# Block 1's degree step behind piece 18, block 0's root behind mirror 6, the last stores re-ordered, and Newton's step for d on GpSimd

## The chip, the cores and the metric

The kernel runs on one core of one Trainium2 chip. The metric is the device time of one execution in microseconds (us). Before the change the median of 3 runs is 475.28 us (474.3 to 478.28).

## The reference

For each of 8 graphs (batches) there are node features x (2048 x 64, float32) and a weighted adjacency matrix W (2048 x 2048, float32). One matrix A is shared by all of them. Cut to what matters:

```
Ws  = 0.5 * (W + W^T)
A   = sigmoid(U @ U^T)                 # U: 2048 x 16
K   = Ws * A
deg = max(K.sum(-1), 1e-12)
d   = rsqrt(deg)
y   = w_scale * (K * d[:, None] * d[None, :]) @ x
out = layernorm(x + y, axis=-1)        # mean and variance over 64 channels
```

K is symmetric, so only its upper triangle has to be formed, and its lower triangle is the transpose of the upper one. The scale d is applied to x before the product (xs = x * d) and to y after it (dw).

## The kernel before

**Tiles and stages.** The 2048 rows are 16 row tiles of 128, in 4 blocks I = 0..3 of 4 tiles (S = 4). Of row tile t the upper triangle holds 16 - t column tiles; where it is over 1024 wide it is cut in two. That gives 24 pieces p = 0..23 a batch (tiles 0 to 7 two pieces each, 8 to 15 one each); blocks end with pieces 7, 15, 19 and 23. For each piece SP loads adj into K and the packed transpose into a ring L; VectorE (DVE) does `sum_piece` (K += L, L309) and `times_a` (K *= A, with the row sums into `part`, L316). TensorE (PE) transposes tiles of K (L247); ScalarE (ACT) writes them back as the lower triangle (`mirror`, L472) and takes their row sums. Those row sums together give deg.

**Degree step.** `scale_step(b, I, k)`, k = 0..6, runs on DVE: k = 0 reduces `part` (L338) and waits for the block's last diagonal mirror (`k_low`), k = 1 makes deg (L341); ACT takes the square root (`root_of_deg`, L484); k = 2 takes the reciprocal (L322), and k = 3 to 5 do one step of Newton's method (L325, L328, L331), which gives d; k = 6 scales x into xs (L353). PE's products for block I (L260) wait for xs.

**The order of DVE is written out by hand.** For each piece p it does `extra(b, p, 0)`, sum of piece p + 1, times_a of piece p, `extra(b, p, 1)`. `SCALE_AT` gives for each block the place of k = 0: it lies in `extra(.., p0, 1)`, and k goes up by one at each half step. Block 0 starts at (0, 10) and block 1 at (0, 16); blocks 2 and 3 are done in the next batch, at pieces 0 and 3. `residual(b - 1)` (L361: xz = y * dw + xz, 16 tiles) stands at the end of `extra(b, 16, 1)`, behind whatever `SCALE_AT` has put there, and waits for PE's transposed y (`y_ready`, L270). In the last batch the steps of blocks 2 and 3 follow the last piece with no piece work between them.

**The order of ACT.** Mirrors in the order of CHUNKS; `root_of_deg(b, 0)` after mirror n = 7 of block 0, `root_of_deg(b, 1)` after mirror n = 5 of block 1; between them the normalisation of batch b - 2 one tile at a time (L501) and its store; `drain_y` (L479) copies y out of PSUM, half m at a time.

**The order of PE.** STAGES interleaves transposes of block I with products of the block before it. In the stage of block 1 come y's transpose m = 0, products, y's transpose m = 1, then block 1's diagonal transposes. The first product of block 0 with m = 1 waits for `yT_ready`.

**The order of SP.** Its loads stand in one queue, K piece and then ring piece; the K load waits until the products of the batch before are through with that row (`product_done`), the ring load until the sum that frees its place is done (`sum_done`).

**The end.** After the last batch: DVE does batch 6's deviation steps, normalises its 16 tiles (L366) and raises `norm_done`; then for each half h `last_residual(h)` and `finish(h)`. ACT issues batch 6's store (it waits for `norm_done`), then drains y (h = 0), squares (L515), root (L529), normalises 8 tiles (L522), and the same for h = 1 with 4 tiles while DVE does 4.

Of the kernel before, what the change touches and what calls it, by code (L numbers as in the profile page):

```python
# [5 lines left out]
def graph_conv_norm(nc: bass.Bass, x: bass.AP, adj: bass.AP, adj_t: bass.AP, u_t: bass.AP, w_scale: bass.AP,  # L6
# [6 lines left out]
    ALU = mybir.AluOpType  # L13
# [74 lines left out]
    CHAIN = [("scale", I, k) for I in range(S) for k in range(7)]  # L88
    SCALE_AT = {0: (0, 10), 1: (0, 16), 2: (1, 0), 3: (1, 3)}
    RESIDUAL_AT = 16  # L90
# [10 lines left out]
    with ctx:  # L101
# [70 lines left out]
        x_in = [sem("x_in_even"), sem("x_in_odd")]  # L172
        out_done = [sem("out_done_even"), sem("out_done_odd")]
        zeros = sem("zeros")
        ident_ready = sem("ident_ready")
# [6 lines left out]
        k_low = sem("k_low")  # L182
        deg_step = sem("deg_step")
        deg_ready = sem("deg_ready")
# [21 lines left out]
        @block.sync  # L206
        def _(sp):
            sp.dma_start(UT, u_t).then_inc(u_in, 16)
            for b in range(B):
                for p, (t, _, c0, c1) in enumerate(PIECES):  # L210
                    I, r = t // S, t % S
                    g = b * NP + p
                    if b:

                        sp.wait_ge(product_done, turn_at(b - 1, I, r, 1) + 1)
                    sp.dma_start(row_piece(p), packed(adj, b, p)).then_inc(piece_in[p], 16)
                    if RING_FREE[g]:
                        sp.wait_ge(sum_done, RING_FREE[g])
                    sp.dma_start(ring_piece(g), packed(adj_t, b, p)).then_inc(piece_in[p], 16)
            for done, count, first, end in ((act_last_done, 1, 0, NT // 2), (last_done, 1, NT // 2, 3 * NT // 4),  # L220
                                            (act_last_done, 2, 3 * NT // 4, NT)):
                sp.wait_ge(done, count)
                sp.dma_start(out[B - 1, :, first * C:end * C],
                             xz[:, (B - 1) % 3, first:end, :].rearrange("p t c -> p (t c)")).then_inc(
                                 out_done[(B - 1) % 2], 16)
            for b in (B - 2, B - 1):
                sp.wait_ge(out_done[b % 2], 16 * (b // 2 + 1) + 32 * (b == B - 1))

        @block.tensor
        def _(pe):  # L230
# [64 lines left out]
            for n, (I, r, m) in enumerate(LAST_TURNS):  # L295
                product(B - 1, I, r, m)
                if n == 2 * S + 1:
                    transpose_y(B - 1, 0)
# [3 lines left out]
        def _(dve):  # L302
# [30 lines left out]
            def scale_step(b, I, k):  # L333
                cols, at = slice(I * S, (I + 1) * S), 5 * (S * b + I)
                if k == 0:
                    dve.wait_ge(k_up, b * NP + BLOCK_PIECES[I])
                    dve.wait_ge(k_low, chunk_at(b, I, I, S - 1) + 1)
                    nc.vector.reduce_sum(deg2[:, cols], part[:, cols, :], AX.X).then_inc(deg_step, 1)  # L338
                elif k == 1:
                    dve.wait_ge(deg_step, at + 1)  # L340
                    nc.vector.tensor_scalar(deg[:, cols], deg2[:, cols], 0.5, EPS_DEG, ALU.mult,  # L341
                                            ALU.max).then_inc(deg_ready, 1)
                elif k < 6:
                    if k == 2:
                        dve.wait_ge(root_ready, S * b + I + 1)
                    rsqrt_step(k - 2, 0, deg[:, cols], root[:, cols], d[:, cols], cols, deg_step, deg_step, at + 1)
                else:
                    dve.wait_ge(deg_step, at + 5)
                    if I == 0:
# [53 lines left out]
            def finish(h):  # L403
# [7 lines left out]
                dve.wait_ge(rstd_ready, n + 1)  # L411
                nc.vector.tensor_tensor(shift[:, cols], nmean[:, cols], rstd[:, cols], ALU.mult).then_inc(shift_ready, 1)
                if h:
                    for t in range(NT // 2, 3 * NT // 4):
                        last = normalise_tile(B - 1, t)
                    last.then_inc(last_done, 1)

# [43 lines left out]
        def _(act):  # L461
# [56 lines left out]

            def last_normalise(h, first, end):
                act.wait_ge(shift_ready, B - 1 + h)  # L520
                for t in range(first, end):
# [24 lines left out]
            for b in range(B):  # L546
# [3 lines left out]
                for n, (J, c) in enumerate(CHUNKS[0]):  # L550
# [3 lines left out]
                    if b >= 2:  # L554
                        normalise(b - 2, CHUNK_BASE[0] + n)
                    if n == 7:
                        root_of_deg(b, 0)
# [3 lines left out]
                for n, (J, c) in enumerate(CHUNKS[1]):  # L561
                    mirror(b, 1, J, c)
                    if b >= 2:
                        normalise(b - 2, CHUNK_BASE[1] + n)
                    if n == 5:
                        root_of_deg(b, 1)
# [20 lines left out]
            root_of_var(B - 2)  # L587
            store(B - 2)
            drain_y(B - 1, 0)
            last_squares(0)  # L590
            last_root(0)
            last_normalise(0, 0, NT // 2)
            drain_y(B - 1, 1)
            last_squares(1)
            last_root(1)
            last_normalise(1, 3 * NT // 4, NT)

        @block.gpsimd
        def _(pool):
            nc.gpsimd.memset(ident[:, :], 0.0).then_inc(zeros, 1)  # L600
            pool.wait_ge(zeros, 1)
            nc.gpsimd.affine_select(out=ident[:, :], in_=ident[:, :], compare_op=ALU.not_equal, fill=1.0, base=0,
                                    pattern=[[-1, P]], channel_multiplier=1).then_inc(ident_ready, 1)


# [45 lines left out]
```

## Time and profile before

| What | Value |
|---|---|
| median of 3 runs | 475.28 us (474.3 to 478.28) |
| the profiled execution's own time | 475.88 us |
| its span (first to last instruction) | 473.5 us |
| DVE busy | 397.8 us, 84% |
| PE busy | 390.8 us, 83% |
| ACT busy | 267.6 us, 57% |
| POOL (GpSimd) busy | 0.7 us, 6 instructions |
| mean DMA rate over the span | 322 GB/s |

A share of busy time is a mean over the whole span: no engine is above 84%, so what sets the time is read from waits and from the order of events within one batch. A row of the timeline gives the start in us from the span's start, the duration, engine, line, operation, tiles, a count, and in brackets the engine's idle time before it with what ended that idle time. On DVE an instruction starts in the records some 0.1 us before the one ahead of it has ended, so steps are taken from start to start.

### The profile page before, as it was taken

How to read it: one execution, taken by the hardware profiler on the slowest of the kernel's cores; microseconds unless marked ns; L12 is line 12 of the kernel's file. 1: busy time of each engine (PE TensorE's matmuls, PEld its weight loads, DVE VectorE, ACT ScalarE, POOL GpSimd, SP SyncE). 2: the span in 40 equal slices, each digit the busy share in tenths (PEclk: the TensorE clock that was granted, in tenths of full speed). 3: DMA queues.
4: the chain of work that ended last, by engine and by line, in shares of the span. 5: the costliest groups of instructions: out<-in, count | busy, mean ns of one | idle time of the engine just before them, and what ended most of it. 6: DMA issues, size and time to landing. Idle time of an engine off the chain costs nothing.

```text
span 473.5 us, 7548 instructions
## 1 busy us (share of the span) xinstructions
PE 390.8 (83%) x2128; PEld 194.1 (41%) x2128; DVE 397.8 (84%) x1148; ACT 267.6 (57%) x1039; POOL 0.7 (0%) x6
## 2 busy tenths in 40 slices
PE   3945988999698878988798878988798879988870
PEld 2943533554154433553244433553244433553220
DVE  1888999989977999979987999879987999875433
ACT  2956531653557654873557654873557654873544
POOL 0000000000000000000000000000000000000000
PEclk9999999999989999999899999999899998999976
DMA  7999999979999699979999799979999799950011
GB/s 274 410 400 400 395 359 405 400 284 322 406 399 331 255 357 403 400 254 350 397 399 385 259 358 405 397 253 344 400 398 388 261 347 404 399 196 1 0 45 44
DMA packets 58215, 152.54 MB, mean 322 GB/s; under 512 B 6592, under 2 KB 12992, under 8 KB 58048
## 3 DMA queue, kind: packets, MB, share of 16 engines
q1 hardware_dynamic: 55872, 144.20, 80.8%
q10 hardware_dynamic: 2304, 7.87, 4.4%
q8 instruction: 18, 0.29, 0.2%
q14 instruction: 21, 0.17, 0.1%
HBM read 147.85 MB, written 4.19 MB: 321 GB/s over the span
## 4 chain that ended last, share of the span: by engine, by line
DVE 44%; PE 34%; DMA 7%; ACT 7%; issue 6%; SPq 1%; ACTq 0%; DVEq 0%
PE acc L260 19%; DVE K L316 17%; DVE K L309 15%; PE psM L247 12%; DMA L<-in_adj_t_dram 7%; DVE xz L361 6%; ACT K L472 3%; PE psY L270 2%; DVE xs L353 2%; ACT psY L515 1%; ACT psY L489 1%; ACT xz L501 1%; DVE nwt L325 1%; DVE xz L366 1%; ACT xz L522 1%
## 5 line engine op out<-in xcount | busy, mean ns | idle before, releaser
L260 PE MATMUL acc<-K,xs 128*64 128x512 f32 x640 | 185.5, 609 | 11.9 <-issue 9.8
L309 DVE TENSOR_TENSOR K<-K,L 128x1024 f32<-128x1024 f32 (+4 forms) x192 | 173.8, 908 | 8.5 <-DMA L<-in_adj_t_dram 8.0
L316 DVE SCALAR_TENSOR_TENSOR K<-K,A 128x1024 f32<-128x1024 f32 (+4 forms) x192 | 173.6, 907 | 0.0
L260 PE MATMUL acc<-low,xs 128*64 128x512 f32 x384 | 128.0, 637 | 29.5 <-DVE xs L353 29.5
L472 ACT ACTIVATE low<-psM 128x512 f32<-128x512 f32 x192 | 112.6, 595 | 62.4 <-PE psM L247 62.2
L247 PE MATMUL psM<-ident,K 128*128 128x128 f32 x960 | 125.6, 281 | 18.6 <-DVE K L316 17.1
L247 PEld LDWEIGHTS psM<-ident,K 128*128 128x128 f32 x960 | 105.8, 142 | 81.9 <-issue 51.8
L472 ACT ACTIVATE K<-psM 128x128 f32<-128x128 f32 (+2 forms) x96 | 35.8, 381 | 91.1 <-PE psM L247 91.0
L260 PEld LDWEIGHTS acc<-K,xs 128*64 128x64 f32 x640 | 48.4, 137 | 71.3 <-issue 68.4
L260 PEld LDWEIGHTS acc<-low,xs 128*64 128x64 f32 x384 | 33.1, 144 | 93.4 <-issue 55.4
L501 ACT ACTIVATE xz<-xz,shift,rstd 128x64 f32<-128x64 f32 x96 | 41.6, 433 | 0.0
L472 ACT ACTIVATION_READ_ACCUMULATOR low<-psM 128x1 f32 x192 | 38.9, 203 | 0.0
L489 ACT ACTIVATE psY<-xz,nmean 128x64 f32<-128x64 f32 x112 | 34.1, 304 | 0.0
L361 DVE SCALAR_TENSOR_TENSOR xz<-psY,dw,xz 128x64 f32<-128x64 f32 x128 | 26.9, 281 | 6.3 <-PE psY L270 6.3
L338 DVE TENSOR_REDUCE deg<-part 128x4 f32<-128x24 f32 x32 | 5.5, 173 | 23.7 <-ACT K L472 23.6
L489 ACT ACTIVATION_READ_ACCUMULATOR psY<-xz,nmean 128x1 f32 x112 | 21.4, 191 | 0.0
L472 ACT ACTIVATION_READ_ACCUMULATOR K<-psM 128x1 f32 x96 | 19.3, 201 | 0.0
L322 DVE RECIPROCAL inv<-root 128x4 f32<-128x4 f32 x32 | 5.6, 176 | 13.3 <-ACT root L484 13.3
L236 PE MATMUL acc<-low 16*128 16x512 f32 (+1 forms) x20 | 10.2, 1004 | 7.5 <-DMA low<-in_u_t_dram 7.5
L316 DVE DVE_READ_ACCUMULATOR K<-K,A 128x1 f32 x192 | 15.8, 82 | 0.0
L353 DVE TENSOR_TENSOR xs<-xz,d 128x256 f32<-128x256 f32 x32 | 13.4, 420 | 0.1
L484 ACT ACTIVATE root<-deg 128x4 f32<-128x4 f32 x32 | 6.5, 204 | 10.9 <-DVE deg L341 8.4
(45 smaller groups left out, 154.2 us busy)
## 6 DMA issues: line engine op xcount, KB each, us to landing
K<-in_adj_dram SPq DMA_DIRECT2D x40, 448.0 KB, 6.5
L<-in_adj_t_dram SPq DMA_DIRECT2D x40, 448.0 KB, 5.9
K<-in_adj_dram SPq DMA_DIRECT2D x32, 512.0 KB, 6.1
L<-in_adj_t_dram SPq DMA_DIRECT2D x32, 512.0 KB, 5.5
K<-in_adj_dram SPq DMA_DIRECT2D x40, 384.0 KB, 7.6
L<-in_adj_t_dram SPq DMA_DIRECT2D x40, 384.0 KB, 7.5
K<-in_adj_dram SPq DMA_DIRECT2D x40, 320.0 KB, 7.8
L<-in_adj_t_dram SPq DMA_DIRECT2D x40, 320.0 KB, 8.1
```

The source lines that it names most:

```text
L236: nc.tensor.matmul(outer_bank[k % NB][:, 0:n], UT[32 * g:32 * g + R, t * P:(t + 1) * P], UT[32 * g:32 * g + R, q0:q0 + n], start=True, sto ...
L247: last = nc.tensor.transpose(psM[:, g % S, r * P:(r + 1) * P], moving(I, J, r)[:, c * P:(c + 1) * P], ident[:, :])
L260: last = nc.tensor.matmul(acc[h * C:(h + 1) * C, m * SQ:(m + 1) * SQ], xs[:, I * S + r, :], moving(I, 2 * m + h, r), start=(I == 0 and r = ...
L270: last = nc.tensor.transpose(psY[:, m * SQ + q * P:m * SQ + (q + 1) * P], yT[m][:, q * P:(q + 1) * P], ident[:, :])
L309: nc.vector.tensor_tensor(row_piece(p), row_piece(p), ring_piece(b * NP + p), ALU.add).then_inc(sum_done, 1)
L316: nc.vector.scalar_tensor_tensor(row_piece(p), row_piece(p), 1.0, a_piece(p), ALU.mult, ALU.mult, accum_out=part[:, t, k:k + 1]).then_inc( ...
L353: nc.vector.tensor_tensor(xs[:, cols, :], xz[:, b % 3, cols, :], d[:, cols].unsqueeze(2).to_broadcast([P, S, C]), ALU.mult).then_inc(xs_re ...
L361: return nc.vector.scalar_tensor_tensor(z, y_tile(t), dw[:, t:t + 1], z, ALU.mult, ALU.add, accum_out=zsum[:, t:t + 1])
L472: nc.scalar.activation(to, psM[:, g % S, 0:n * P], ACT.Copy, accum_out=part[:, J * S + c, 2 + I:3 + I]).then_inc(k_low, 1)
L484: nc.scalar.activation(root[:, cols], deg[:, cols], ACT.Sqrt).then_inc(root_ready, 1)
L489: last = nc.scalar.activation(psY[:, t * C:(t + 1) * C], xz[:, b % 3, t, :], ACT.Square, bias=nmean[:, t:t + 1], accum_out=zsq[:, t:t + 1])
L501: last = nc.scalar.activation(xz[:, b % 3, t, :], xz[:, b % 3, t, :], ACT.Identity, bias=shift[:, t:t + 1], scale=rstd[:, t:t + 1])
```

## The change

- `SCALE_AT`: block 1's k = 0 goes from (0, 16) to (0, 18), so its reduce stands behind the residual and behind times_a of piece 18, and its xs behind times_a of piece 21 (before: 19).
- ACT: block 0's root after mirror n = 5 (before 7); block 1's root after mirror n = 8 of its block (before 5).
- Newton's step for d leaves DVE (k = 3, 4, 5 are empty now) and is done on GpSimd in four plain operations, each waiting for the one before: r*r, times deg, times -0.5 plus 1.5, times r. DVE's xs waits for `d_ready`. The step for the layer norm stays on DVE.
- The end: batch 6's store moves from ACT's queue to SP's; half 0 of batch 7 is normalised by DVE (8 tiles, and no shift for that half) and not by ACT; PE's transpose of y (m = 0) goes two products later (index 11 for 9). SP's last stores wait for other counts.

```diff
-    SCALE_AT = {0: (0, 10), 1: (0, 16), 2: (1, 0), 3: (1, 3)}
+    SCALE_AT = {0: (0, 10), 1: (0, 18), 2: (1, 0), 3: (1, 3)}
...
+            sp.wait_ge(norm_done, B - 1)
+            sp.dma_start(out[B - 2], xz[:, (B - 2) % 3, :, :].rearrange("p t c -> p (t c)")).then_inc(last_out, 16)
-            for done, count, first, end in ((act_last_done, 1, 0, NT // 2), (last_done, 1, NT // 2, 3 * NT // 4),
-                                            (act_last_done, 2, 3 * NT // 4, NT)):
+            for done, count, first, end in ((last_done, 1, 0, NT // 2), (last_done, 2, NT // 2, 3 * NT // 4),
+                                            (act_last_done, 1, 3 * NT // 4, NT)):
...
-                if n == 2 * S + 1:
+                if n == 2 * S + 3:
                     transpose_y(B - 1, 0)
...
-                elif k < 6:
-                    if k == 2:
-                        dve.wait_ge(root_ready, S * b + I + 1)
-                    rsqrt_step(k - 2, 0, deg[:, cols], root[:, cols], d[:, cols], cols, deg_step, deg_step, at + 1)
-                else:
-                    dve.wait_ge(deg_step, at + 5)
+                elif k == 2:
+                    dve.wait_ge(root_ready, S * b + I + 1)
+                    nc.vector.reciprocal(inv[:, 0, cols], root[:, cols]).then_inc(inv_ready, 1)
+                elif k == 6:
+                    dve.wait_ge(d_ready, S * b + I + 1)
...
-                nc.vector.tensor_tensor(shift[:, cols], nmean[:, cols], rstd[:, cols], ALU.mult).then_inc(shift_ready, 1)
                 if h:
-                    for t in range(NT // 2, 3 * NT // 4):
-                        last = normalise_tile(B - 1, t)
-                    last.then_inc(last_done, 1)
+                    nc.vector.tensor_tensor(shift[:, cols], nmean[:, cols], rstd[:, cols],
+                                            ALU.mult).then_inc(shift_ready, 1)
+                for t in range(NT // 2, 3 * NT // 4) if h else range(NT // 2):
+                    last = normalise_tile(B - 1, t)
+                last.then_inc(last_done, 1)
...
-                    if n == 7:
+                    if n == 5:
                         root_of_deg(b, 0)
...
-                    if n == 5:
+                    if n == 8:
                         root_of_deg(b, 1)
...
             root_of_var(B - 2)
-            store(B - 2)
             drain_y(B - 1, 0)
             last_squares(0)
             last_root(0)
-            last_normalise(0, 0, NT // 2)
             drain_y(B - 1, 1)
             last_squares(1)
             last_root(1)
-            last_normalise(1, 3 * NT // 4, NT)
+            last_normalise(3 * NT // 4, NT)
...
+            for n in range(B * S):
+
+                cols, at = slice(n % S * S, (n % S + 1) * S), 3 * n
+                r, w = inv[:, 0, cols], nwt[:, 0, cols]
+                pool.wait_ge(inv_ready, n + 1)
+                nc.gpsimd.tensor_tensor(w, r, r, ALU.mult).then_inc(d_step, 1)
+                pool.wait_ge(d_step, at + 1)
+                nc.gpsimd.tensor_tensor(w, w, deg[:, cols], ALU.mult).then_inc(d_step, 1)
+                pool.wait_ge(d_step, at + 2)
+                nc.gpsimd.tensor_scalar(w, w, -0.5, 1.5, ALU.mult, ALU.add).then_inc(d_step, 1)
+                pool.wait_ge(d_step, at + 3)
+                nc.gpsimd.tensor_tensor(d[:, cols], w, r, ALU.mult).then_inc(d_ready, 1)
```

## Rows read from the trace of the kernel before

**Rows 1.** Waits of the whole span: who waited for whom, total us, times, longest.
```profile
DVE deg L338 <- ACT K L472: 23.6, 8, 3.8
...
DVE inv L322 <- ACT root L484: 13.3, 11, 3.6
```
**Rows 2.** Timeline of PE: batch starts, y's transpose, the waits for xs.
```profile
79.06 0.87 PE L247 MATMUL psM<-ident,K 128*128 128x128 f32 x6 [1.88 <-DVE K L316]
...
345.11 0.88 PE L247 MATMUL psM<-ident,K 128*128 128x128 f32 x6 [0.62 <-DVE K L316]
...
363.33 0.66 PE L270 MATMUL psY<-ident,xs 128*128 128x128 f32 x4
...
375.63 0.64 PE L260 MATMUL acc<-low,xs 128*64 128x512 f32 x1 [1.60 <-DVE xs L353]
...
389.36 5.35 PE L260 MATMUL acc<-low,xs 128*64 128x512 f32 x16 [2.83 <-DVE xs L353]
...
398.41 0.87 PE L247 MATMUL psM<-ident,K 128*128 128x128 f32 x6 [0.26 <-DVE K L316]
```
**Rows 3.** Timeline of DVE about the residual, batch 1 and batch 6.
```profile
98.09 0.18 DVE L338 TENSOR_REDUCE deg<-part 128x4 f32<-128x24 f32 x1 [1.54 <-ACT K L472]
...
361.81 1.22 DVE L316 SCALAR_TENSOR_TENSOR K<-K,A 128x1024 f32<-128x1024 f32 x1
...
366.09 0.18 DVE L338 TENSOR_REDUCE deg<-part 128x4 f32<-128x24 f32 x1 [3.06 <-ACT K L472]
366.21 0.28 DVE L361 SCALAR_TENSOR_TENSOR xz<-psY,dw,xz 128x64 f32<-128x64 f32 x1
```
**Rows 4.** Timeline of DVE, block 1's reciprocal and Newton step.
```profile
371.64 0.17 DVE L322 RECIPROCAL inv<-root 128x4 f32<-128x4 f32 x1
...
371.93 0.82 DVE L309 TENSOR_TENSOR K<-K,L 128x640 f32<-128x640 f32 x1
...
373.54 0.16 DVE L328 SCALAR_TENSOR_TENSOR nwt<-nwt,deg 128x4 f32<-128x4 f32 x1
...
373.82 0.68 DVE L309 TENSOR_TENSOR K<-K,L 128x512 f32<-128x512 f32 x1
```
**Rows 5.** Timeline of DVE, block 1's xs, block 2's reciprocal, block 3's reduce.
```profile
375.16 0.42 DVE L353 TENSOR_TENSOR xs<-xz,d 128x256 f32<-128x256 f32 x1
...
377.39 0.28 DVE L309 TENSOR_TENSOR K<-K,L 128x128 f32<-128x128 f32 x1
...
384.13 0.18 DVE L322 RECIPROCAL inv<-root 128x4 f32<-128x4 f32 x1
...
389.22 0.17 DVE L338 TENSOR_REDUCE deg<-part 128x4 f32<-128x24 f32 x1
```
**Rows 6.** Timeline of ACT: block 2's root, block 3's last diagonal mirror.
```profile
382.02 0.20 ACT L484 ACTIVATE root<-deg 128x4 f32<-128x4 f32 x1
...
386.64 0.49 ACT L472 ACTIVATE K<-psM 128x384 f32<-128x384 f32 x1
```
**Rows 7.** Timeline of POOL, its only instruction that waits for another of its own.
```profile
1.17 0.29 POOL L602 TENSOR_SCALAR_AFFINE_SELECT ident<-ident 128x128 f32<-128x128 f32 x1 [0.23 <-POOL ident L600]
```
**Rows 8.** Timeline of the end, DVE and then ACT.
```profile
447.31 3.66 DVE L366 TENSOR_SCALAR xz<-xz,nmean,rstd 128x64 f32<-128x64 f32 x16
...
453.24 0.28 DVE L361 SCALAR_TENSOR_TENSOR xz<-psY,dw,xz 128x64 f32<-128x64 f32 x1 [2.27 <-PE psY L270]
...
463.46 0.28 DVE L361 SCALAR_TENSOR_TENSOR xz<-psY,dw,xz 128x64 f32<-128x64 f32 x1 [4.01 <-PE psY L270]
...
451.45 0.59 ACT L479 COPY yT<-acc 128x512 f32<-128x512 f32 x1 [5.08 <-DVE xz L366]
...
459.48 2.76 ACT L522 ACTIVATE xz<-xz,shift,rstd 128x64 f32<-128x64 f32 x8 [1.07 <-DVE shift L412]
```
**Rows 9.** DMA totals: stretch 331 to 359, then 345.1 to 398.4.
```profile
DMA packets 4051, 11.12 MB, mean 397 GB/s; under 512 B 448, under 2 KB 448, under 8 KB 4050
...
DMA packets 7210, 18.95 MB, mean 355 GB/s; under 512 B 802, under 2 KB 1570, under 8 KB 7205
```

More of the change, by code:

```diff
@@ L173, in graph_conv_norm @@
         out_done = [sem("out_done_even"), sem("out_done_odd")]
+        last_out = sem("last_out")
         zeros = sem("zeros")
@@ L182, in graph_conv_norm @@
         k_low = sem("k_low")
-        deg_step = sem("deg_step")
+        deg2_ready = sem("deg2_ready")
+        inv_ready = sem("inv_ready")
+        d_step = sem("d_step")
+        d_ready = sem("d_ready")
         deg_ready = sem("deg_ready")
@@ L224, in _ @@
                              xz[:, (B - 1) % 3, first:end, :].rearrange("p t c -> p (t c)")).then_inc(
-                                 out_done[(B - 1) % 2], 16)
-            for b in (B - 2, B - 1):
-                sp.wait_ge(out_done[b % 2], 16 * (b // 2 + 1) + 32 * (b == B - 1))
+                                 last_out, 16)
+            for b in (B - 4, B - 3):
+                sp.wait_ge(out_done[b % 2], 16 * (b // 2 + 1))
+            sp.wait_ge(last_out, 64)
         @block.tensor
@@ L333, in scale_step @@
             def scale_step(b, I, k):
-                cols, at = slice(I * S, (I + 1) * S), 5 * (S * b + I)
+                cols = slice(I * S, (I + 1) * S)
                 if k == 0:
@@ L337, in scale_step @@
                     dve.wait_ge(k_low, chunk_at(b, I, I, S - 1) + 1)
-                    nc.vector.reduce_sum(deg2[:, cols], part[:, cols, :], AX.X).then_inc(deg_step, 1)
+                    nc.vector.reduce_sum(deg2[:, cols], part[:, cols, :], AX.X).then_inc(deg2_ready, 1)
                 elif k == 1:
-                    dve.wait_ge(deg_step, at + 1)
+                    dve.wait_ge(deg2_ready, S * b + I + 1)
                     nc.vector.tensor_scalar(deg[:, cols], deg2[:, cols], 0.5, EPS_DEG, ALU.mult,
                                             ALU.max).then_inc(deg_ready, 1)
-                elif k < 6:
-                    if k == 2:
-                        dve.wait_ge(root_ready, S * b + I + 1)
-                    rsqrt_step(k - 2, 0, deg[:, cols], root[:, cols], d[:, cols], cols, deg_step, deg_step, at + 1)
-                else:
-                    dve.wait_ge(deg_step, at + 5)
+                elif k == 2:
[3 more added lines that the diff above has]
+                    dve.wait_ge(d_ready, S * b + I + 1)
                     if I == 0:
@@ L517, in last_squares, with last_normalise @@
                 last.then_inc(zsq_ready, 1)
-            def last_normalise(h, first, end):
-                act.wait_ge(shift_ready, B - 1 + h)
+            def last_normalise(first, end):
+                act.wait_ge(shift_ready, B - 1)
                 for t in range(first, end):
```

## The prediction, made before the result was known

> **What bounds the kernel now.** I read the waits of the whole span first. DVE waits 23.6 us in 8 places for ACT's last diagonal mirror before a degree reduce, and 13.3 us for roots [rows 1]. Then I read one batch, from block 0's transposes at 345.11 to the same point at 398.41, in the timelines of PE, DVE and ACT [rows 2]. The period is 53.30 us; from 79.06 to 398.41 there are six, 53.2 us each. The loop that sets it: DVE's last times_a of block 0 releases PE (idle 0.62 and 0.26 us ahead of it); PE works and at 363.33 + 0.66 = 363.99 has y's second transpose ready. DVE has ended times_a of piece 16 at 361.81 + 1.22 = 363.03, but the next in its order is block 1's reduce, which waits 3.06 us, till 366.09. Only then comes the residual, at 366.21, though its own y was ready at 363.99 [rows 2, 3]. From there DVE works nearly without a gap to the next 398.4. So a period is PE's path to 363.99, a detour of 2.2 us for the reduce, and DVE's work after it. The reader is to see that the wait for the mirrors is on the loop, the 2.83 us that PE waits for xs [rows 2] is not: PE is held there by DVE.
>
> **The parts, one by one** (as times of this batch; the loop's own terms in us a period).
>
> *Block 1's reduce behind piece 18.* The residual now waits for y alone and starts at 363.99 + 0.04 = 364.03 for 366.21: -2.18. The reduce itself (366.09 to 366.21, [rows 3]) is paid later: +0.12. By then the mirrors it waits for, done at 366.09, are past, for piece 18 comes after the residual. Net -2.06. In batch 1 the wait was 1.54 [rows 3], half of the others', so about -1.4 there; batch 0 has no residual.
>
> *Newton's step off DVE.* From reciprocal to the next sum took 371.93 - 371.64 = 0.29; with the reciprocal alone I take 0.10, as it overlaps like its neighbours: -0.19. The other two operations took 373.82 - 373.54 = 0.28 [rows 4]. Together -0.47 a block. Blocks 1, 2 and 3 lie on DVE's part of the loop: -1.4. Block 0's lies ahead of the residual, where DVE now waits for y: it gives nothing, and neither does the earlier root of block 0, whose wait (part of the 13.3 us, [rows 1]) also lies there. DVE then arrives some 1.4 us sooner and waits about 2.4 us. On ACT the root now stands ahead of mirrors 6 and 7. If it had to wait there for deg, those mirrors would be late, and through drain_y so would y's transpose; but deg is ready then, so I cost it at nothing.
>
> *Block 1's root behind mirror 8.* It passes three mirrors and the issue of a store. deg comes about 2 us later than before against the residual, so a root at the old place would hold the mirrors queued behind it on ACT; at the new one it meets a deg that is ready. I cost it at nothing; if the reciprocal had to wait, PE's turn would be late, as below.
>
> *What the later xs costs PE.* xs of block 1 now comes behind four more piece operations (sums 21 and 22, times_a 20 and 21). Today they run from the end of the xs step, 375.16 + 0.34 = 375.50, to 377.39: +1.89 [rows 5]. Against that -2.06 and -0.47: it starts at 374.5 for 375.16, and PE's products at 375.0 for 375.63, 0.65 earlier [rows 2]. All that hangs on PE in this stretch moves by 0.65 only, while DVE moves by 2.5 and more. Two of its waits come close. Block 2's root ends at 382.22 - 0.65 = 381.57 [rows 6]; its reciprocal is wanted at 384.13 - 2.06 - 0.47 = 381.6: no wait. Block 3's reduce is wanted at 389.22 - 2.06 - 0.94 = 386.2 [rows 5]; its last mirror ends, with its accumulator read, at about 387.2 - 0.65 = 386.55 [rows 6]: **+0.4**. PE's wait for block 2's xs falls from 2.83 to about 0.4, so PE isn't late at the next block 0.
>
> *GpSimd's four operations.* None like them is in the trace. The nearest row is a dependent instruction of POOL that took 0.29 after an idle 0.23, so 0.52 a step and 2.1 for four, an upper bound as it works on 128 columns for 4; the lower bound is DVE's own step of about 0.2, 0.8 for four [rows 4, 7]. I take 1.5, between them. The cover from reciprocal to xs is two sums and two times_a, 1.9 us for block 1 now (its smallest pieces), about 4 us for blocks 2 and 3: it fits. If the cover were gone, as in the last batch, it costs the whole chain. What remains is whether DVE and GpSimd hinder each other. No row shows both at work. Bounds: nothing, or 0.29 for each of the 12 operations on the loop, 3.5 a period. I take **+0.6**, 0.05 each, near the lower end since an operation reads 4 columns and DVE's read 128 to 1024.
>
> The Trainium skill (SBUF — State Buffer, Who interferes with whom) speaks against this part: a VectorE instruction with two SBUF inputs and a GpSimd instruction that reads SBUF contend for a shared read port, and the later to start is blocked until the other has finished. Both the sums and times_a are such; no run shown here bears it out yet. By that rule the time would be the second case below, about 463.
>
> *Sum for a period*: -2.06 - 1.4 + 0.4 + 0.6 = -2.5, so 50.8. Five periods -12.5; batch 1, with 0.7 less, -1.8. Ahead of 79.06 DVE waits for DMAs and three blocks' Newton steps (1.4) can give at most 1.4, at least nothing: -0.7.
>
> *The end.* In batch 7 PE's path after the residual is 0.65 earlier. Block 3's Newton has no cover there: 1.5 on GpSimd for 0.6 on DVE, so products of block 3 are up to 0.9 late. y's first half drained only at 451.45, since ACT stood at the store that waits for DVE's normalisation (3.66, [rows 8]), idle 5.08. With the store on SP, the drain follows the product at about 447.2; four products and the transpose end at about 451.2, and the normalisation at 450.3: the residual starts at 451.25 for 453.24. The root and Newton of half 0 end 6.0 later as before (459.48 - 453.24 less the shift, [rows 8]), DVE's 8 tiles take half of 3.66: the second residual starts at 451.25 + 6.0 + 1.83 = 459.1 for 463.46, since ACT's drain is no longer behind 2.76 us of its own tiles. From there all is as before. -4.3. SP has only the stores left in its queue; batch 6's store starts as before, beside them.
>
> *Total*: -0.7 - 1.8 - 12.5 - 4.3 = -19.3. The profiled execution took 475.88, 0.6 above the median; 475.9 - 19.3 = 456.6, and against the median **456**.
>
> **The rivals.**
>
> *The port takes Newton's gain back.* Each GpSimd operation gets in only between two of DVE's, so the fourth starts when the fourth of DVE's ends, just where xs wants d. That is one step more, 0.2 to 0.5, and three holds of DVE of about 0.1: some 0.6 a block for 0.05 x 4 counted: +0.4 x 3 = 1.2 a period, 7 in all: 463. For it: DVE's queue has no gap there. Against: so small operations.
>
> *DMA becomes the bound.* A period moves 18.95 MB, and at 397 GB/s, the mean of a stretch that is always busy [rows 9], that is 47.7 us. With the 3 us in which the ring is full during the residual it is 50.8, as long as my period. A little less rate gives 51.5: +4 in all, 460.
>
> *The wait moves on.* If block 1's xs or root comes 2 us late, PE is late for blocks 2 and 3, and their roots hold DVE: the 2.06 go. What stays is the end: 471 to 474.
>
> *Slower: GpSimd is shut out.* DVE's two-input operations follow each other overlapping, so GpSimd gets in only when DVE stands, that is at the wait for d: the chain of 2.1 [rows 7] stands bare on DVE, less 0.47, +1.6 a block, 4.9 on the loop's three blocks against the -1.66 (with the 0.4) of the moved reduce: +3.2 a period, 19 in six, less 3 at the end: 491. It decides from a bare wait of about 1.2 us a block. For it: DVE is 84% busy. Against: it waits here and there, and times_a is followed by an accumulator read without SBUF input.
>
> **How the numbers follow.** A measurement tells about 1%, 5 us, from no change. My forecast, 450 to 459: 0.46. The port's or the DMA's share, 459 to 467: 0.30. The wait that moves on: 0.10, of which half within 1%. Slower: 0.09. Faster than 450, with DVE unhindered and the lower bounds everywhere (450 to 453 by the sum without the 0.6): 0.05. The range 449.5 to 469 leaves out about 2 in 10. Faster by over 1%: 0.83; within 1%: 0.08; slower: 0.09.
>
> **What would show it.** Right: no idle time before L338 in the middle of a batch and 2 us before L361, released by PE; a period of 50 to 51 us; block 3's reduce with a short wait for ACT; PE's wait for block 2's xs under 1 us; drain_y of the end no longer released by DVE's L366. GpSimd's chain: DVE waits before L353 tell how late d is; a longer mean of L309 and L316 would tell of the port. Wrong: an idle time of over 1 us before each L353, waits of L309 for DMA in every batch, or POOL steps of over 0.5 us.

## The result, and the profile after

The changed kernel takes 457.82 us (median of 4 runs, 457.74 to 459.8) beside 475.08 us for the kernel before (474.3 to 478.28, 4 runs). The ratio is 0.9634, 95% interval 0.9583 to 0.9685. The prediction was 456, range 449.5 to 469. The profiled execution took 459.8 us with a span of 457.4, so it stands 2 us above its own median; its mean granted TensorE clock was 0.977, that of the other three runs 0.982 to 0.985 (the last section tells what such a difference costs).

Below are the waits of the changed kernel over the whole span (who waited for whom: total us, times, longest). Its line numbers are its own: L316 is the sum (before L309), L345 the reduce (L338), L352 block reciprocal (L322), L359 xs (L353), L367 the residual (L361), L254 PE's transposes (L247), L267 its products (L260).

```profile
PE psM L254 <- DVE K L323: 19.9, 9, 6.3
PE acc L267 <- DVE xs L359: 18.7, 17, 2.1
DVE K L316 <- DMA L<-in_adj_t_dram: 17.8, 30, 2.3
DVE xz L367 <- PE psY L277: 9.8, 8, 1.8
...
DVE inv L352 <- ACT root L491: 7.0, 3, 3.6
...
DVE deg L345 <- ACT K L479: 6.0, 5, 3.3
...
DVE xs L359 <- POOL d L620: 2.3, 2, 1.2
```

The reduce's 23.6 us and the roots' 13.3 [rows 1] are down to 6.0 and 7.0, most of them at the last batch. Three waits are new or larger: the residual for y, the sums for DMA, and xs for GpSimd's d.

The timeline of PE and then of DVE in the same batch as before, b = 6 (start, duration, operation, idle time before it):

```profile
335.74 0.87 PE L254 MATMUL psM<-ident,K 128*128 128x128 f32 x6 [1.63 <-DVE K L323]
...
353.96 0.66 PE L277 MATMUL psY<-ident,xs 128*128 128x128 f32 x4
...
365.86 0.64 PE L267 MATMUL acc<-low,xs 128*64 128x512 f32 x1 [1.20 <-DVE xs L359]
...
386.83 0.88 PE L254 MATMUL psM<-ident,K 128*128 128x128 f32 x6 [2.38 <-DVE K L323]
```
```profile
351.19 1.09 DVE L316 TENSOR_TENSOR K<-K,L 128x896 f32<-128x896 f32 x1 [0.43 <-DMA L<-in_adj_t_dram]
...
354.65 0.28 DVE L367 SCALAR_TENSOR_TENSOR xz<-psY,dw,xz 128x64 f32<-128x64 f32 x1 [1.23 <-PE psY L277]
...
377.55 0.18 DVE L345 TENSOR_REDUCE deg<-part 128x4 f32<-128x24 f32 x1 [0.25 <-ACT K L479]
```

Against [rows 2, 3]: the residual comes 354.65 - 335.74 = 18.91 us after block 0's transposes start (before 366.21 - 345.11 = 21.10): -2.19. From the residual to the next block 0 it is 32.18 us (before 32.20): unchanged in this batch, with waits of 0.25 us for block 3's mirror and 0.24 us for a DMA in it. The period is 51.09 for 53.30. From block 0 of batch 1 to block 0 of batch 7:

```profile
80.41 0.87 PE L254 MATMUL psM<-ident,K 128*128 128x128 f32 x6 [1.89 <-DVE K L323]
```

386.83 - 80.41 = 306.4, 51.1 a period, for 319.35, 53.2. That is -12.9; what lies before it (batch 0 and block 0 of batch 1) cost +1.35 (80.41 for 79.06), the end after it -4.5 (457.4 - 386.83 = 70.6 for 473.5 - 398.41 = 75.1). Sum -16.1, the difference of the two spans.

The six periods are not equal: 51.21, 50.67, 50.83, 51.37, 51.24 and 51.10 us. From batch 2 on the residual stands in each of them 18.98 us behind the end of block 0's times_a. What differs is the stretch from there to the next block 0, 31.69 to 32.39 us, and the longer ones have a sum that waits for its DMA there (batches 4 and 5):

```profile
266.06 1.23 DVE L316 TENSOR_TENSOR K<-K,L 128x1024 f32<-128x1024 f32 x1 [0.97 <-DMA L<-in_adj_t_dram]
...
322.28 1.09 DVE L316 TENSOR_TENSOR K<-K,L 128x896 f32<-128x896 f32 x1 [0.85 <-DMA L<-in_adj_t_dram]
```

GpSimd's four operations of one Newton step beside DVE's large pieces (block 2), and then in the last batch, with DVE idle:

```profile
372.74 0.95 POOL L614 TENSOR_TENSOR nwt<-inv 128x4 f32<-128x4 f32 x1 [7.40 <-DVE inv L352]
373.77 1.06 POOL L616 TENSOR_TENSOR nwt<-nwt,deg 128x4 f32<-128x4 f32 x1
374.92 0.92 POOL L618 TENSOR_SCALAR nwt<-nwt 128x4 f32<-128x4 f32 x1
375.92 0.92 POOL L620 TENSOR_TENSOR d<-nwt,inv 128x4 f32<-128x4 f32 x1
...
423.84 0.20 POOL L614 TENSOR_TENSOR nwt<-inv 128x4 f32<-128x4 f32 x1 [7.40 <-DVE inv L352]
424.12 0.20 POOL L616 TENSOR_TENSOR nwt<-nwt,deg 128x4 f32<-128x4 f32 x1
424.40 0.19 POOL L618 TENSOR_SCALAR nwt<-nwt 128x4 f32<-128x4 f32 x1
424.68 0.20 POOL L620 TENSOR_TENSOR d<-nwt,inv 128x4 f32<-128x4 f32 x1
```

Alone, a step takes 0.28 us from start to start and the four 1.04. Beside DVE each ends 0.05 us after the piece operation of DVE that it met, so the four take 4.1 us here, and as little as 1.84 in block 1, whose pieces are small. Spans on POOL are rough in a profile, but the steps from start to start, 1.00 to 1.15 us, say the same. DVE's operations did not get longer: the page gives L316 a mean of 905 ns and L323 906, for 908 and 907 of the same two before. d comes 0.1 to 0.2 us after DVE would take it.

The end, first DVE and then ACT:

```profile
435.33 3.66 DVE L372 TENSOR_SCALAR xz<-xz,nmean,rstd 128x64 f32<-128x64 f32 x16
...
439.50 0.28 DVE L367 SCALAR_TENSOR_TENSOR xz<-psY,dw,xz 128x64 f32<-128x64 f32 x1 [0.51 <-PE psY L277]
...
445.55 1.87 DVE L372 TENSOR_SCALAR xz<-xz,nmean,rstd 128x64 f32<-128x64 f32 x8
447.34 0.28 DVE L367 SCALAR_TENSOR_TENSOR xz<-psY,dw,xz 128x64 f32<-128x64 f32 x1
```
```profile
435.49 0.58 ACT L486 COPY yT<-acc 128x512 f32<-128x512 f32 x1 [1.11 <-PE acc L267]
```

ACT's drain is released by PE and no longer by DVE's normalisation [rows 8]; the residuals start 7.84 us apart for 10.22.

### The profile page after: what moved, and what is told of

The parts are those of the page before. It is cut to its first block, busy times and chain, and to the rows that moved or that the text cites. A ratio compares the mean times of both kernels' runs of the same rounds, so it can differ in the third digit from the quotient of the medians.

```text
span 457.4 us, 7579 instructions
## 1 busy us (share of the span) xinstructions
PE 387.6 (85%) x2128; PEld 193.5 (42%) x2128; DVE 390.2 (85%) x1059; ACT 264.1 (58%) x1031; POOL 83.4 (18%) x134
## 4 chain that ended last, share of the span: by engine, by line
PE 37%; DVE 27%; DMA 15%; POOL 9%; issue 7%; ACT 3%; SPq 1%; ACTq 0%; POOLq 0%; DVEq 0%
PE acc L267 22%; DMA L<-in_adj_t_dram 15%; PE psM L254 13%; DVE K L316 9%; DVE K L323 8%; DVE xz L367 6%; POOL nwt L616 2%; POOL nwt L614 2%; POOL d L620 2%; POOL nwt L618 2%; PE psY L277 2%; DVE xs L359 1%; ACT psY L522 1%; ACT K L479 1%; SPq L220 1%
## 5 line engine op out<-in xcount | busy, mean ns | idle before, releaser
L267 PE MATMUL acc<-K,xs 128*64 128x512 f32 x640 | 185.4, 609 | 11.8 <-issue 9.8
L316 DVE TENSOR_TENSOR K<-K,L 128x1024 f32<-128x1024 f32 (+4 forms) x192 | 173.4, 905 | 18.6 <-DMA L<-in_adj_t_dram 17.8
L323 DVE SCALAR_TENSOR_TENSOR K<-K,A 128x1024 f32<-128x1024 f32 (+4 forms) x192 | 173.3, 906 | 0.0
L254 PE MATMUL psM<-ident,K 128*128 128x128 f32 x960 | 127.1, 282 | 20.2 <-DVE K L323 19.9
L254 PEld LDWEIGHTS psM<-ident,K 128*128 128x128 f32 x960 | 107.0, 144 | 85.4 <-DVE K L323 53.3
L267 PE MATMUL acc<-low,xs 128*64 128x512 f32 x384 | 123.1, 611 | 16.6 <-DVE xs L359 16.6
L614 POOL TENSOR_TENSOR nwt<-inv 128x4 f32<-128x4 f32 x32 | 21.4, 668 | 339.1 <-DVE inv L352 339.1
L267 PEld LDWEIGHTS acc<-K,xs 128*64 128x64 f32 x640 | 48.1, 137 | 71.9 <-issue 69.4
L267 PEld LDWEIGHTS acc<-low,xs 128*64 128x64 f32 x384 | 31.5, 137 | 75.4 <-issue 49.2
L367 DVE SCALAR_TENSOR_TENSOR xz<-psY,dw,xz 128x64 f32<-128x64 f32 x128 | 26.9, 278 | 9.8 <-PE psY L277 9.8
L616 POOL TENSOR_TENSOR nwt<-nwt,deg 128x4 f32<-128x4 f32 x32 | 22.9, 714 | 2.5
L620 POOL TENSOR_TENSOR d<-nwt,inv 128x4 f32<-128x4 f32 x32 | 20.6, 642 | 2.7
L479 ACT ACTIVATION_READ_ACCUMULATOR K<-psM 128x1 f32 x96 | 19.3, 201 | 0.0
L618 POOL TENSOR_SCALAR nwt<-nwt 128x4 f32<-128x4 f32 x32 | 18.0, 561 | 2.8
L359 DVE TENSOR_TENSOR xs<-xz,d 128x256 f32<-128x256 f32 x32 | 13.6, 424 | 4.5 <-POOL d L620 2.3
```

The source lines that it names most:

```text
L254: last = nc.tensor.transpose(psM[:, g % S, r * P:(r + 1) * P], moving(I, J, r)[:, c * P:(c + 1) * P], ident[:, :])
L267: last = nc.tensor.matmul(acc[h * C:(h + 1) * C, m * SQ:(m + 1) * SQ], xs[:, I * S + r, :], moving(I, 2 * m + h, r), start=(I == 0 and r = ...
L316: nc.vector.tensor_tensor(row_piece(p), row_piece(p), ring_piece(b * NP + p), ALU.add).then_inc(sum_done, 1)
L323: nc.vector.scalar_tensor_tensor(row_piece(p), row_piece(p), 1.0, a_piece(p), ALU.mult, ALU.mult, accum_out=part[:, t, k:k + 1]).then_inc( ...
L367: return nc.vector.scalar_tensor_tensor(z, y_tile(t), dw[:, t:t + 1], z, ALU.mult, ALU.add, accum_out=zsum[:, t:t + 1])
L479: nc.scalar.activation(to, psM[:, g % S, 0:n * P], ACT.Copy, accum_out=part[:, J * S + c, 2 + I:3 + I]).then_inc(k_low, 1)
```

## The experiments

"Undisturbed period" below is the distance between the ends of block 0's times_a in two batches with TensorE's clock at full speed between them, from batch 2 on (in batch 1 y is ready 1.3 us sooner). Such a period has two parts: up to the residual, and from the residual on. Read from the profiled execution of each kernel, in us:

| Kernel | Undisturbed periods | of it, from the residual on |
|---|---|---|
| before (the dips late in three of them cost nothing, see the last section) | 53.26 to 53.30 | 32.10 to 32.13 |
| changed | 50.67, 50.83, 51.37, 51.24, 51.10 | 31.69 to 32.39 |
| changed again (experiment 6) | 50.81, 50.70, 50.70 | 31.83, 31.71, 31.71 |
| 1, Newton back on DVE | 51.33, 51.72, 51.50 | 32.35, 32.74, 32.53 |
| 8, half ring loads | 50.70, 50.69, 50.69 | 31.71 in each |
| 9, early drain | 49.30, 50.26, 49.13 | 31.71, 32.22, 31.95 |
| 10, early drain, half loads | 48.89, 48.88 | 31.71 in each |
| 11, early drain, Newton on DVE | 49.54 | 32.35 |

**1. Newton back on DVE**, all else as changed.
```diff
-                    nc.vector.reciprocal(inv[:, 0, cols], root[:, cols]).then_inc(inv_ready, 1)
-                elif k == 6:
+                    nc.vector.reciprocal(inv[:, 0, cols], root[:, cols]).then_inc(d_step, 1)
+                elif k < 6:
+                    rsqrt_step(k - 2, 0, deg[:, cols], root[:, cols], d[:, cols], cols, d_ready, d_step,
+                               3 * (S * b + I))
+                else:
```


> The changed kernel (457.8 us) with Newton's step for d back on DVE in three operations; the schedule, the roots and the end stay as changed. Theory 1 (Newton's saving was eaten): in the changed kernel DVE's stretch from the residual to the next block 0 is as long as before (32.1 us), since sums now wait for DMAs (17.8 us in all for 8.0) and xs for d. Then DVE work that comes back takes the place of those waits: 457 to 460 us, waits of the sums for DMA down to about 9 us. Rival 2 (Newton's saving is in the time, and something else in the stretch grew): each period gets 1.4 us longer on its three blocks, six periods: 465 to 468 us.

462.5 us, ratio 0.9704 (0.9634 to 0.9774); the changed kernel beside experiment 6 had 0.965 (0.9602 to 0.9698). The times lie between the two theories and their intervals overlap, so this pair alone decides nothing; the waits do more:
```profile
DVE xz L370 <- PE psY L277: 12.2, 7, 2.7
DVE K L316 <- DMA L<-in_adj_t_dram: 12.1, 18, 2.3
```
Sums wait 12.1 us for DMA where the changed kernel has 17.8: part of what Newton's step set free does turn into these waits. Where no sum waits behind the residual, the stretch from there on is 32.35 us, and 31.71 with GpSimd: in this schedule GpSimd's share is worth 0.64 us a period.

**2. Only the schedule** (reduce at piece 18, both roots moved) on the kernel before.
```diff
-    SCALE_AT = {0: (0, 10), 1: (0, 16), 2: (1, 0), 3: (1, 3)}
+    SCALE_AT = {0: (0, 10), 1: (0, 18), 2: (1, 0), 3: (1, 3)}
...
-                    if n == 7:
+                    if n == 5:
...
-                    if n == 5:
+                    if n == 8:
```


> The kernel before with block 1's reduce at piece 18 and both roots moved; Newton on DVE and the old end. The sum of the prediction gives the moved reduce 2.06 us a period and the end 4.3 us. Theory 1: against the run of before (475.1) 6 x 2.06 less 1 to 2 us for batch 0, where block 1's root stands behind a mirror that comes late: 463 to 466 us. Rival 2 (Newton's saving is in the changed kernel's time, so the schedule gives less): 468 to 471 us.

469.5 us, 0.9852 (0.9774 to 0.9931): inside the rival's span. Its periods are not what differs: six take 309.6 us, 51.6 each, and the shortest after batch 1's is 51.36. It lost 3.2 us ahead of them, where batch 0 ran with a low clock and a root came 3.75 us late, and one period took 53.0. So the rival's time came by another way, and the median is no clean measure of the schedule. It does single out the end, the one thing in which experiment 1 differs from it: from batch 7's block 0 to the last instruction experiment 1 takes 70.4 us and this one 74.9.

**3. Only GpSimd's Newton** on the kernel before (the semaphores and the loop of the change, the schedule and the end as before).
```diff
-                elif k < 6:
...
+                elif k == 6:
+                    dve.wait_ge(d_ready, S * b + I + 1)
```


> The kernel before with only Newton's step for d on GpSimd. There the loop is set by the reduce's wait and DVE's stretch, and DMA waits are few (8.0 us in all). Prediction's sum: 1.4 saved less 0.6 a period: 469 to 472 us. Theory 1 (one GpSimd operation gets in for each of DVE's, d comes just as xs wants it, small waits before xs and the stretch already close to the DMAs): 471 to 475 us. Rival (GpSimd holds DVE up by more than it takes off): over 476 us.

472.8 us, 0.9926 (0.9888 to 0.9963), 10 runs: a small gain, in theory 1's span. The waits [rows 1] stay:
```profile
DVE deg L341 <- ACT K L474: 24.8, 8, 3.4
DVE inv L348 <- ACT root L486: 15.8, 10, 3.6
```

**4. Only block 1's reduce at piece 18** (the first line of experiment 2's diff).

> The kernel before with only block 1's reduce at piece 18; roots at their old places, Newton on DVE, old end. If the roots' places cost nothing, it equals the kernel with both roots moved within 2 us. Theory 1: block 1's root now stands ahead of mirrors 6 to 10 and waits about 1.5 us for deg in each batch, but ACT has 3 us of idle time behind them, and in batch 0 the root isn't late (2.5 us less there): 461 to 466 us. Rival (the root's wait on ACT holds PE's transposes up and eats the gain): 468 to 473 us.

466.2 us, 0.9783 (0.9726 to 0.984), 0.2 above theory 1's span: -2.2% of the whole change's -3.7%. The undisturbed periods are 51.33, 51.75 and 51.92; the two longer ones have a wait for DMA of 0.35 and 0.42 us behind the residual. By the prediction's terms it would be 53.27 - 2.06 = 51.21. Ahead of the residual DVE then waits for a root and for y:
```profile
190.41 0.18 DVE L322 RECIPROCAL inv<-root 128x4 f32<-128x4 f32 x1 [1.17 <-ACT root L484]
...
200.59 0.28 DVE L361 SCALAR_TENSOR_TENSOR xz<-psY,dw,xz 128x64 f32<-128x64 f32 x1 [1.00 <-PE psY L270]
```
Together 2.17 us. In the same batch experiment 2, with the roots moved, has no wait for a root, 1.27 for y and 0.64 for DMAs, 1.91 in all, and the residual comes at the same place, 18.99 us behind block 0's times_a: in a full period moving the roots neither costs nor gains. The intervals of 2 and 4 overlap.

**5. GpSimd writes only**: four memsets in place of the four operations, from the changed kernel.
```diff
-                nc.gpsimd.tensor_tensor(w, r, r, ALU.mult).then_inc(d_step, 1)
+                nc.gpsimd.memset(w, 1.0).then_inc(d_step, 1)
```


> The changed kernel with each of GpSimd's four operations of the Newton step replaced by a memset of the same 4 columns, so it reads nothing (d is a constant; that part is left out). Only the profile counts. Theory 1 (a GpSimd instruction that reads waits until DVE's two-input operation is through): the four no longer take 0.9 us each beside DVE's pieces but 0.1 to 0.2, the chain ends 1 us after the reciprocal, and DVE's waits ahead of xs (0.09 each) go. Rival (the chain is slow because of the hand-over by semaphores or because GpSimd itself is slow beside DVE, read or write): still 0.6 us and more each.

Block 2's chain in its timeline of POOL:
```profile
371.76 0.10 POOL L614 MEMSET nwt<- 128x4 f32 x1 [8.49 <-DVE inv L352]
371.92 0.10 POOL L616 MEMSET nwt<- 128x4 f32 x1
372.08 0.10 POOL L618 MEMSET nwt<- 128x4 f32 x1
372.24 0.10 POOL L620 MEMSET d<- 128x4 f32 x1
```
All 128 take 0.10 us, and from start to start they are 0.16 apart where the reading operations are 1.00 to 1.15 apart, between the same operations of DVE. So it is the reading that waits: the hand-over by semaphores is the same, and GpSimd alone does the reading operations in 0.28 a step. DVE's waits for d are gone but for the last batch; the two shortest undisturbed periods are 50.35 and 50.48 for 50.7, so the port costs at least 0.2 to 0.35 a period, and somewhat more if waits are taken off, since behind the residual a sum waits 0.34 and 0.37 us for its DMA in these two and at most 0.25 in the periods of 50.7 (one execution, 457.5 us).

**6. The changed kernel again**, as the base of the next three.

> The changed kernel itself, once more, as the base for the three beside it. 456 to 460 us; ratio to the kernel before 0.96 to 0.97.

460.05 us, 0.965 (0.9602 to 0.9698). Its six runs are 457.3, 457.4, 457.9 and 462.3, 462.5, 462.5. Its undisturbed periods are 50.69, 50.70 and 50.81.

**7. Residual behind piece 17**, from the changed kernel.
```diff
-    RESIDUAL_AT = 16
+    RESIDUAL_AT = 17
```


> The changed kernel with the residual one piece later (behind times_a of piece 17). Theory 1 (what holds DVE ahead of the residual is only y, ready 18.98 us after the end of block 0's times_a, and DVE stands there 1.0 to 1.8 us a period): the wait goes, 1 us off six periods, less what the DMAs take back: 450 to 455 us, sums' waits for DMA somewhat up, from 17.8 us. Rival (a period is set by the DMAs: 18.95 MB at 397 GB/s and 3 us of a full ring): the sums' waits for DMA grow by as much as the wait for y shrinks, 456 to 459 us.

457.7 us, 0.9595 (0.9556 to 0.9633), in the rival's span; 2.4 below experiment 6, intervals overlap. Its undisturbed periods are 50.42, 50.42 and 50.76. The wait for y fell from 13.8 to 2.6 us; waits for roots came in its place (11.2 for 7.0), and the sums' waits for DMA hardly grew (17.7 for 16.8), so the rival's reason doesn't hold either. The wait moved on to the roots.

**8. Half of each ring load left out** from batch 1 on, from the changed kernel.
```diff
-                    sp.dma_start(ring_piece(g), packed(adj_t, b, p)).then_inc(piece_in[p], 16)
+                    half = (c1 - c0) // (2 if b else 1)
+                    sp.dma_start(ring_piece(g)[:, 0:half], packed(adj_t, b, p)[:, 0:half]).then_inc(piece_in[p], 16)
```


> The changed kernel with only half of each ring piece loaded in batches 1 to 7, a quarter less to load in all (the sums read what an older load left in the other half; that part of the computation is left out). Theory 1 (Newton's saving was turned into waits for DMA): these waits (12 us in batches 1 to 7) go; those ahead of the residual only lengthen its wait for y, the 0.7 us a period behind it are gained: 450 to 454 us. Rival (the DMAs are no bound and the gain went to contention of DVE with GpSimd): 456 to 459 us.

460.4 us, 0.9665 (0.9626 to 0.9704): by the median no gain against experiment 6, and a little above even the rival's span.
```profile
DVE xz L368 <- PE psY L278: 24.3, 8, 4.2
...
DVE K L317 <- DMA L<-in_adj_t_dram: 6.9, 6, 2.3
```
The waits for DMA went (6.9 for 16.8, what is left lies in loads of batch 0) and the wait for y grew by as much (24.3 for 13.8). Part of that growth is the clock: with the clock low on block 0, y comes 1.6 us later, and that happened in four batches here and in three of experiment 6's profile. Its undisturbed periods are 50.69 or 50.70, as experiment 6's best. So the waits for DMA that stand ahead of the residual lie in the shadow of the wait for y and cost nothing. Those behind it are not in that shadow: from the residual on this kernel takes 31.71 us in all six periods, the changed kernel 31.69 to 32.39, which adds up to 2.0 us in its first profile and to 0.8 in experiment 6's. The times agree if runs with the same clock are compared: all four here have a mean granted clock of 0.971 to 0.975 and take 460.2 to 461.8 us; the three of experiment 6 at 0.971 to 0.975 take 462.3 to 462.5. Both theories were half right: the waits for DMA cost some 1 to 2 us in all (an estimate from these stretches and runs).

**9. ACT's second drain two mirrors earlier**, from the changed kernel.
```diff
+                    if b and n == 13:
+                        drain_y(b - 1, 1)
                     mirror(b, 0, J, c)
...
-                if b:
-                    drain_y(b - 1, 1)
```


> The changed kernel with ACT's drain of y's second half two mirrors earlier, ahead of mirror 13 of block 0. PE's first product with m = 1 waits 1.58 us for it in each period. Theory 1 (the path from block 0's times_a to the residual goes over this drain): the residual starts about 1.5 us earlier after that point, 17.5 for 18.98 us, till DVE itself isn't there sooner: 1.0 to 1.3 us a period, 450 to 454 us. Rival (PE is busy up to its own limit or the DMAs bound the period): 456 to 459 us.

452.8 us, 0.9456 (0.9402 to 0.9509; the ratio of the two medians is 0.951), clear of experiment 6's interval, and faster than both kernels. y's second transpose now starts 16.42 us after block 0's transposes, 18.22 in the changed kernel (353.96 - 335.74):
```profile
329.88 0.87 PE L254 MATMUL psM<-ident,K 128*128 128x128 f32 x6 [1.64 <-DVE K L323]
...
346.30 0.66 PE L277 MATMUL psY<-ident,xs 128*128 128x128 f32 x4
```
Waits for y fall to 2.8 us in all, those for DMA are 17.8. Undisturbed periods are 49.13, 49.30 and 50.26.

**10. Early drain and half ring loads**, both.

> The early drain (ACT's second drain ahead of mirror 13) together with half of each ring piece left out of the loads from batch 1 on (that part is left out of the computation). Theory 1 (with the early drain the wait for y is gone and a period is DVE's own work plus its waits for DMA, 1.1 to 2.2 us): without these waits 1 to 1.5 us a period less than the early drain alone (452.8 us): 443 to 448 us. Rival (another wait, of roots or of xs on PE, comes at once): 450 to 453 us.

449.2 us, 0.9417 (0.9357 to 0.9478), between the two theories; the interval overlaps experiment 9's. Undisturbed periods are 48.88 and 48.89 for 49.13, 49.30 and 50.26: here the loads cost 0.25 to 1.4 a period. With them halved DVE waits for y again, 13.2 us in all for 2.8, and the period is y's path once more, 17.18 to the residual and 31.71 from there. At a mean clock of 0.968 to 0.972 its runs take 451.0 and 452.0 us, experiment 9's 452.7 to 454.1.

**11. Early drain, Newton on DVE** (experiment 1's and 9's edits).

> The early drain with Newton's step for d back on DVE. Theory 1 (DMAs are the bound there, so DVE's work less or more changes little): 452 to 455 us for 452.8 with the step on GpSimd, waits of the sums for DMA under 12 us for 17.8. Rival (DVE bounds the period and GpSimd's part is worth its 1.4 + 0.5 less 0.5 us): 459 to 463 us.

459.3 us, 0.964 (0.9598 to 0.9683), clear of experiment 9: here GpSimd's share is worth 6.5 us. The rival has the time. Some 3.8 us of it are the stretch from the residual on (32.35 for 31.71, six times), and the two runs with the same mean clock, 0.969, are as far apart, 457.1 and 453.2 us. The rest is the clock, below.

**12. Early drain and residual behind piece 17**, both.

> The early drain and the residual one piece later, both. Theory 1 (DVE has hardly a wait for y left, 2.8 us in all): the later residual frees one more ring piece ahead of it, so DMAs stand a little less: 449 to 453 us. Rival (xs of block 1 or y's own users come late): over 454 us.

453.1 us, 0.9484 (0.9437 to 0.9531): as experiment 9, at the upper edge of theory 1's span. Waits for y 0.5, for DMA 14.6 us in all.

## Why the prediction was right, step by step

The terms of the sum beside the two profiled executions, in us:

| Term | Forecast | Measured |
|---|---|---|
| up to block 0 of batch 1 | -0.7 | +1.35 |
| batch 1's period | -1.8 | -0.1 (51.21 for 51.34) |
| five periods, batches 2 to 6 | -12.5 | -12.8 (255.2 for 268.0) |
| the end | -4.3 | -4.5 |
| sum | -19.3 | -16.1 |

Two of these measured terms hold a fall of TensorE's clock on block 0, 1.6 us each. One fell in batch 1 of the changed kernel: without it that term is about -1.8, as forecast. The other fell in batch 2 of the kernel before (54.90 for 53.27): without it the five periods gained 11.2 and not 12.8. So five periods that look as forecast were 1.3 us short of it.

**The moved reduce: right.** -2.18 ahead of the residual was forecast, -2.19 measured, and experiment 4, which does it alone, gives 51.33 at its best where the step says 51.21. It is the largest part.

**Newton's step: right in what it frees, about right in what comes back, with one term missing.** On DVE's stretch of 15 pieces the operations of three blocks are 1.40 us less, as forecast. Compared from start to start in two undisturbed stretches (before 32.10, experiment 6 31.71), this comes back: 0.22 for the reduce (forecast 0.12), 0.34 behind block 2's xs, the wait for block 3's mirror in it 0.24 (forecast 0.4), and 0.52 ahead of the three xs, where DVE waits for d (forecast 0.6, put down to DVE's holds). Forecast sum -2.5 a period; 53.27 to 50.70 is -2.6 in the best periods, but the changed kernel's five undisturbed ones have a mean of 51.04, -2.2. The missing 0.3 are mostly sums that wait for DMA behind the residual, a term that the sum did not have and only a rival did. That the price of GpSimd came out at 0.5 was luck in its mechanism: I spread it over 12 holds of DVE, and it was three short waits for d.

**The port.** The trace shows each reading operation of GpSimd held until DVE's beside it has ended, up to 1.06 us for 0.20 alone, and experiment 5 shows that writes are not held. By the Trainium skill (SBUF — State Buffer, Who interferes with whom) it is just so: a VectorE instruction with two SBUF inputs blocks a GpSimd one that reads, not one that only writes. The trace agrees. The rival that I built on it was right that each operation of GpSimd costs one of DVE's as cover, and wrong by one place: the fourth starts as DVE's third ends (375.92, DVE's third 374.70 + 1.08 = 375.78) and ends with DVE's fourth (376.84, DVE's 376.79). So d is late by 0.17 a block, not by 0.6. GpSimd was not shut out: between two of DVE's it always got in, and DVE's two kinds of piece operations kept their means.

**DMA as the bound: not for this kernel, but not free.** The waits for DMA doubled, 8.0 to 17.8, which looks like the bound. Experiment 8 took most of them away and the best period stayed at 50.7; what it gained is the 0 to 0.7 a period that stood behind the residual. With y ready sooner (experiments 9 and 10) they cost 0.25 to 1.4 a period.

**The wait for y: right in place, smaller in size.** Forecast about 2.4 us, measured 1.0 to 1.8 in the profiled batches: waits for DMA ahead of it take the rest.

**The end: right.** -4.3 forecast, -4.5 measured, and 4.6 between experiments 1 and 2, which differ in the end alone. Newton's chain uncovered took 1.33 from reciprocal to xs (429.98 to 431.31) where I took 1.5, and PE's wait for it was 0.35, so the second residual came 7.8 us after the first as worked out.

**Batch 0: wrong, most likely by the clock.** -0.7 forecast, +1.35 in the profiled execution: block 1's root there came 2.5 us late. It isn't the root's new place alone: experiment 3 has the old place and waits 2.61, experiment 1 the new one and waits 0.79. The mean granted clock between 38 and 60 us was 0.84 in the changed kernel and in experiment 3, and 0.92 in experiment 1. Experiment 12 has the same code in batch 0 and had full clock there (1.00): the root came 0.79 late, and PE was at block 0 of batch 1 at 78.71, which is -0.35. The mean clock is not all of it: experiment 6, also at 0.92 but with the fall some 4 us later than experiment 1, had its root 2.43 late. No run was made for this alone. The prediction's sum had no term for the clock.

## What to carry to other kernels

Look at what stands in front of a wait in an engine's own order: an operation whose input was ready was 2.2 us late each period, since one that was not ready stood ahead of it. A wait that grows after a change is no bound yet: take its cause away, and look stretch by stretch. Here what stood ahead of a longer wait cost nothing, and what stood behind it cost its full length. Two medians that agree can hide such a gain when the clocks of the runs differ. Small dependent steps can go to GpSimd beside a busy DVE if there are as many of DVE's operations to cover them as there are steps, since each reading step costs one of those; with four for four d came 0.17 us late.

## What the runs showed of the hardware that I had not expected

The times of one kernel fall into groups, 457.4 and 462.5 in experiment 6, and they go with TensorE's granted clock. Two periods of that kernel, PE's first transposes of block 0 and the granted clock of the first 3.3 us behind them (columns: busy us of PE, PEld, DVE, ACT, POOL with counts, then granted clock, DMA share, GB/s):

```profile
184.59 0.87 PE L254 MATMUL psM<-ident,K 128*128 128x128 f32 x6 [1.82 <-DVE K L323]
...
235.39 1.47 PE L254 MATMUL psM<-ident,K 128*128 128x128 f32 x6 [2.08 <-DVE K L323]
```
```profile
235.50:238.80 3.30, 3.30 (x12) 1.73 (x14) 2.79 (x8) 1.42 (x6) 0.00 (x0) 0.50 1.04 399
184.60:187.90 3.30, 3.30 (x20) 1.75 (x21) 3.12 (x8) 1.21 (x6) 0.00 (x0) 1.00 1.02 395
```

After an idle 2.08 us the clock was granted at 0.50, the lower of its two levels (1.2 of 2.4 GHz), and after 1.82 at 1.00; the same six transposes took 1.47 and 0.87 us, and the residual came 20.61 us after block 0's last times_a in place of 18.98. Each such dip on block 0 costs 1.6 us of the period. Three of them would make the 5 us between the groups. Only the mean clock of the other runs is known, 0.971 to 0.975 for the three long ones and 0.982 to 0.985 for the three short; 3.3 us at half clock lower the mean over 460 us by 0.0036, so three dips account for that difference as well (an estimate). In the kernel before three of the four dips of batches 2 to 6 fell elsewhere:

```profile
335.50:338.70 3.20, 2.64 (x8) 0.80 (x10) 3.13 (x11) 2.37 (x15) 0.00 (x0) 0.50 1.02 413
```

This one begins in PE's 2.8 us wait for block 2's xs, whose products then took 4.99 us for 3.65 and still ended before DVE did: it cost nothing. The change shortened that wait to between 0.6 and 1.6 and lengthened the one ahead of block 0 (0.3 to 2.0 us before, 1.6 to 2.4 after), where every delay of PE is on the loop. A dip in the middle of a batch is not always free: in experiment 9's last period one fell on the products behind block 1's xs and the transposes between them (0.53 granted from 360.7 to 364.0), block 2's root came 1.48 us late, and the period took 51.40. Experiment 11 has the dip on block 0 in each of five periods, experiment 9 in two; their runs' mean clocks are 0.957 to 0.969 and 0.969 to 0.986, which is the direction of the 2.7 us that are left of the 6.5 (not worked out further). One of experiment 11's:

```profile
184.30:187.50 3.20, 3.20 (x9) 0.64 (x6) 3.17 (x10) 0.42 (x2) 0.00 (x0) 0.50 1.04 398
```

Which idle time brings a dip and which doesn't, no run here was made to settle. 1.64 and 1.82 us passed without one, and the 2.38 us ahead of 386.83 too; in experiment 10 the idle time ahead of block 0 was 1.97 us in six batches, and four of them got a dip and two did not. So the length of that one idle time does not decide it.
